# Routing work ahead of the finish in expert slots, and pieces of it at other places

**Trace summary.** The page is one execution under the profiler, slowest core; times in us unless marked ns, Lnnn a source line. Parts: engine busy times, 40 slices in busy tenths (PEclk is TensorE's granted clock), DMA queues, the critical chain, the costliest instruction groups (busy, mean ns, idle before and its releaser), DMA issues.

```text
span 875.6 us, 14518 instructions
## 1 busy us (share of the span) xinstructions
PE 816.5 (93%) x4760; PEld 474.1 (54%) x4760; DVE 580.6 (66%) x1371; ACT 487.9 (56%) x1099; POOL 341.4 (39%) x538
## 2 busy tenths in 40 slices
PE   7899999999999999999999977958979999999994
PEld 2334334334334334334334323847969999999993
DVE  2788888788788788788787893354573444444442
ACT  3276767767777777777777674423314444444441
POOL 2312215326226136045043143344374555555532
PEclk9699999999999999999999999979889999999997
DMA  4423122222231231332141248736444666666730
GB/s 133 110 81 90 49 75 74 98 76 71 98 91 56 97 103 50 110 110 68 49 122 63 109 170 326 265 103 242 151 151 167 221 214 222 215 224 214 198 118 1
DMA packets 62083, 113.45 MB, mean 130 GB/s; under 512 B 9711, under 2 KB 48371, under 8 KB 55987
## 3 DMA queue, kind: packets, MB, share of 16 engines
q1 hardware_dynamic: 56585, 97.70, 33.5%
q0 software_dynamic: 4992, 14.43, 5.7%
q10 hardware_dynamic: 432, 0.39, 0.2%
HBM read 74.34 MB, written 13.50 MB: 100 GB/s over the span
## 4 chain that ended last, share of the span: by engine, by line
PE 78%; DVE 10%; ACT 4%; POOL 3%; issue 3%; DMA 1%; SPq 0%; POOLq 0%; ACTq 0%; DVEq 0%
PE value_bank L545 13%; PE score_bank L531 12%; PE keyed_bank L538 11%; PE keyed_bank L744 7%; PE score_bank L744 7%; PE value_bank L754 7%; PE misc L754 6%; PE misc L485 6%; PE misc L494 3%; DVE row_max L1070 3%; PE misc L504 2%; ACT store L909 2%; PE misc L510 1%; PE misc L480 1%; DVE parts L1205 1%
## 5 line engine op out<-in xcount | busy, mean ns | idle before, releaser
L1070 DVE TENSOR_REDUCE row_max<-score_bank 128x1 f32<-128x512 f32 x512 | 335.5, 680 | 79.8 <-PE score_bank L531 76.8
L909 ACT ACTIVATE store<-keyed_bank 128x512 f32<-128x512 f32 x512 | 293.3, 599 | 153.8 <-PE keyed_bank L538 150.9
L531 PE MATMUL score_bank<-store 96*128 96x512 bf16 x512 | 198.7, 392 | 4.8 <-DVE row_max L1070 3.6
L538 PE MATMUL keyed_bank<-store 99*128 99x512 bf16 x512 | 195.7, 385 | 6.8 <-ACT store L909 5.0
L545 PE MATMUL value_bank<-store,values 128*32 128x512 f32 x1024 | 136.6, 608 | 0.1
L531 PEld LDWEIGHTS score_bank<-store 96*128 96x128 bf16 x512 | 49.8, 98 | 157.8 <-DVE row_max L1070 118.7
L538 PEld LDWEIGHTS keyed_bank<-store 99*128 99x128 bf16 x512 | 49.8, 98 | 92.8 <-ACT store L909 62.5
L959 ACT ACTIVATE store<-keyed_bank,wqkv_room 128x128 f32<-128x128 f32 x152 | 43.3, 368 | 93.4 <-PE keyed_bank L744 93.4
L959 ACT ACTIVATE store<-score_bank,wqkv_room 128x128 f32<-128x128 f32 x160 | 45.6, 367 | 80.8 <-PE score_bank L744 80.8
L1468 POOL TENSOR_TENSOR parts<-rest,parts 128x512 bf16<-128x512 f32 x32 | 37.0, 1157 | 104.8 <-ACT parts L872 103.6
L754 PE MATMUL value_bank<-store 128*128 x320 | 72.4, 379 | 0.0
(11 more groups left out here) (181 smaller groups left out, 1033.4 us busy)
## 6 DMA issues: line engine op xcount, KB each, us to landing
store<-w1t SPq DMA_DIRECT2D x26, 1024.0 KB, 6.0
store<-parts SPq DMA_DIRECT2D x189, 128.0 KB, 2.4
values<-w1t SPq DMA_DIRECT2D x13, 1024.0 KB, 6.0
rows_dram<-rows SPq DMA_DIRECT2D x8, 1024.0 KB, 4.5
store<-w2t SPq DMA_DIRECT2D x8, 1024.0 KB, 7.6
wqkv_room<-pack SPq DMA_DIRECT2D x39, 134.0 KB, 5.8
x_in<-x SPq DMA_DIRECT2D x8, 512.0 KB, 3.7
x_res<-x SPq DMA_DIRECT2D x8, 512.0 KB, 3.7
```

Of the source, the lines that this page charges most:

```text
L531: nc.tensor.matmul(score_bank[bank][:], QS[0:STACK, par, head, t * P:(t + 1) * P], KS[0:STACK, par, head, :], start=True, stop=True).then_ ...
L538: nc.tensor.matmul(keyed_bank[i % 2][:], KS[0:FULL, par, head, t * P:(t + 1) * P], QS[0:FULL, par, head, :], start=True, stop=True).then_i ...
L909: nc.scalar.activation(probs[:, g % 2, j, c, :], keyed_bank[i % 2][:], ACT.Exp).then_inc(s_exp, 1)
L1070: nc.vector.reduce_max(row_max[:, k, i:i + 1], score_bank[score_place(i)[0]][:], AX).then_inc(s_rowmax, 1)
```

**Old kernel.**

| What | Before |
|---|---|
| Median of 3 runs | 878.06 us |
| The profiled execution's own time | 877.45 us |
| Its span | 875.6 us |
| Mean granted TensorE clock | 0.968 |
| PE busy | 816.5 us (93%) |
| DVE busy | 580.6 us (66%) |
| ACT busy | 487.9 us (56%) |
| POOL busy | 341.4 us (39%) |
| Chain that ended last, by engine | PE 78%, DVE 10%, ACT 4%, POOL 3%, issue 3% |

**Task.**

```python
def _L0_attn_ref(x, Wq, Wk, Wv):          # B, S, D = 8, 512, 256; 16 heads of 16
    q, k, v = (heads of x @ Wq.T, x @ Wk.T, x @ Wv.T); q, k = _rope(q), _rope(k)
    scores = jnp.einsum('bhqd,bhkd->bhqk', q, k) / np.sqrt(HEAD_DIM)
    return jnp.einsum('bhqk,bhkd->bhqd', jax.nn.softmax(scores, axis=-1), v)   # as (B, S, D)

def _L0_ffn_ref(x, centroids, gamma, beta, W1, b1, W2, b2):   # 8 experts, hidden 1024
    feats = x.reshape(-1, x.shape[-1])
    expert = jnp.argmax(feats @ centroids.T, axis=1)
    alpha = sigmoid(sum(feats * centroids[expert]))
    # the sublayer of a token's expert: h = layernorm(x) * g + b
    # y = x + relu(h @ W1e.T + b1e) @ W2e.T + b2e
    return alpha * y + (1.0 - alpha) * feats

x = x + _layernorm(_L0_attn_ref(_layernorm(x), ...))
x = x + _layernorm(_L0_ffn_ref(_layernorm(x), ...))
```

**Modification.** In the slots, `dve_late` goes ahead of `dve_finish` on VectorE, and GpSimd's scales go ahead of its wait for the slot's moments. TensorE and ScalarE take the feature transposes, the expert scores and the found indices of the late routing at other slots or on the other side of the hidden pass. GpSimd's four products for the late one-hot matrices are split over two slots. In the last attention batch the row maxima of the last group, the residual with its statistics, and the early one-hot, placing and finding pieces move to other places. At the border of the stages the first token tile is transposed ahead of the last value sums, the second ahead of the first hidden pass.

```diff
--- before.py
+++ after.py
@@ -72,6 +72,7 @@
 OUT_BANK = (0, 1, 1, 1)
 MAX_BANK = (1, 0, 0, 0)
 X1_STATS_AT = ((10, 1), (10, 2), (10, 3), (11, 0))
+LAST_X1_STATS_AT = ((9, 2), (9, 3), (10, 0), (10, 1))
 LEAD = 24
 FIRST_MAX_AT = (2, 1)
 WARM = 18
@@ -660,6 +661,9 @@
                 pe_project(0, wk, 1, (0,))
             if at == (8, 0) and not last:
                 pe_project(0, wk, 1, (1,))
+            if at == (8, 0) and last:
+                pe.wait_ge(s_mrest, 4 * b + 3)
+                pe_max_job(pe, b, 3, 0)
             if at == (8, 2):
                 if last:
                     pe.wait_ge(s_attn, 4 * b)
@@ -667,11 +671,9 @@
                     pe.wait_ge(s_rest, 4 * (b + 1) + 3)
                 pe_out_job(pe, 4 * b, 1)
             if at == (9, 1):
-                if last:
-                    pe.wait_ge(s_mrest, 4 * b + 3)
-                else:
+                if not last:
                     pe.wait_ge(s_rest, 4 * (b + 1) + 4)
-                pe_max_job(pe, b, 3, 0)
+                    pe_max_job(pe, b, 3, 0)
             if at == (10, 0) and not last:
                 pe.wait_ge(s_attn, 4 * b + 1)
                 pe_values(1, 0, (0,))
@@ -691,7 +693,7 @@
             if at == (12, 3) and not last:
                 pe.wait_ge(s_v, 2 * (b + 1) + 2)
                 pe_max_job(pe, b + 1, 0, 0)
-            if at == (13, 2) and last:
+            if at == (12, 1) and last:
                 pe_found(pe, 0, score_bank[1])
             if at == (14, 0) and not first:
                 pe.wait_ge(s_feats, TILES * b)
@@ -758,26 +760,26 @@
 
         def pe_slot_step(pe, n):
             expert = expert_reg(pe, n)
+            if n == 4:
+                pe.wait_ge(s_fT, 2 * BATCHES - 1)
+                pe_feats_t(1, side_bank)
+            if n == 5:
+                pe.wait_ge(s_sc, BATCHES)
+                pe_expert_scores_t(side_bank)
+            if n == 6:
+                pe.wait_ge(s_scores, BATCHES)
+                pe_totals(pe, 1, side_bank)
+            if n == 12:
+                pe.wait_ge(s_counts, 4)
+                pe_found(pe, 1, side_bank)
+            if n + 1 < SLOTS:
+                pe_hidden(pe, n + 1)
             if n == 3:
                 pe.wait_ge(s_feats, TILES * BATCHES)
                 pe_feats_t(0)
             if n == 4:
                 pe.wait_ge(s_fT, 2 * BATCHES)
                 pe_expert_scores(side_bank)
-            if n == 6:
-                pe.wait_ge(s_scores, BATCHES)
-                pe_totals(pe, 1, side_bank)
-            if n == 10:
-                pe.wait_ge(s_counts, 4)
-                pe_found(pe, 1, side_bank)
-            if n + 1 < SLOTS:
-                pe_hidden(pe, n + 1)
-            if n == 3:
-                pe.wait_ge(s_fT, 2 * BATCHES - 1)
-                pe_feats_t(1, side_bank)
-            if n == 4:
-                pe.wait_ge(s_sc, BATCHES)
-                pe_expert_scores_t(side_bank)
             if n + 2 < SLOTS:
                 pe_tok_t(pe, n + 2)
             if n == 0:
@@ -816,17 +818,17 @@
                 for s in range(16):
                     pe_slot(pe, b, b % 2, s, first=(b == 0), last=(b == BATCHES - 1))
 
+            pe_tok_t(pe, 0)
             pe.wait_ge(s_attn, UNITS - 2)
             pe_out_job(pe, UNITS - 2, 1)
             pe.wait_ge(s_exp, 16 * UNITS)
             for t in range(TILES):
                 done = pe_values_sum(t, 1, 1, 3)
             done.then_inc(s_pv, 1)
-            pe_tok_t(pe, 0)
+            pe_tok_t(pe, 1)
             pe_hidden(pe, 0)
             pe.wait_ge(s_scores, BATCHES - 1)
             pe_out_job(pe, UNITS - 1, 0)
-            pe_tok_t(pe, 1)
             for n in range(SLOTS):
                 pe_slot_step(pe, n)
 
@@ -960,23 +962,23 @@
                                      ACT.Relu, bias=params_now[:, n % RING, col:col + 1]).then_inc(s_h, 1)
 
         def act_slot_step(act, n):
+            if n == 4:
+                act_feats_t(act, BATCHES - 1, 1, side_bank)
+            if n == 5:
+                act_scores_t(act, BATCHES - 1, side_bank)
+            if n + 1 < SLOTS:
+                act_hidden(act, n + 1)
             if n == 3:
                 act_feats_t(act, BATCHES - 1, 0)
             if n == 4:
                 act_scores(act, BATCHES - 1, side_bank)
-            if n + 1 < SLOTS:
-                act_hidden(act, n + 1)
-            if n == 3:
-                act_feats_t(act, BATCHES - 1, 1, side_bank)
-            if n == 4:
-                act_scores_t(act, BATCHES - 1, side_bank)
             if n + 2 < SLOTS:
                 act_tok_t(act, n + 2)
             if n == 8:
                 act.wait_ge(s_slot_eq, 2)
                 nc.scalar.activation(slot_hot[1][:, :, 0, :], slot_hot[1][:, :, 2, :], ACT.Identity,
                                      scale=cst[:, C_PART:C_PART + 1]).then_inc(s_hot_part, 1)
-            if n == 11:
+            if n == 13:
                 act_minus(act, 1)
 
         @block.scalar
@@ -1008,12 +1010,12 @@
             for s in range(16):
                 act_slot(act, 7, 1, s, last=True)
             act_out(act, UNITS - 2)
+            act_tok_t(act, 0)
             act.wait_ge(s_out_ps, UNITS - 1)
             act_out(act, UNITS - 1)
-            act_tok_t(act, 0)
+            act_tok_t(act, 1)
             act_minus(act, 0)
             act_hidden(act, 0)
-            act_tok_t(act, 1)
             for n in range(SLOTS):
                 act_slot_step(act, n)
 
@@ -1088,14 +1090,17 @@
             at = (s, c)
             if last:
                 dve_early(dve, at)
+            if last and at == (8, 1):
+                dve_max_part(dve, 4 * b + 3, 1, 0)
+                dve_max_rest(dve, 4 * b + 3, 1, 0)
             if first and at == (2, 2):
                 dve_max_part(dve, 1, 1, 0)
             if first and at == (2, 3):
                 dve_max_rest(dve, 1, 1, 0)
-            if at in MAX_AT and not (last and s == 13) and not (first and s == 1):
+            if at in MAX_AT and not (last and s > 8) and not (first and s == 1):
                 g = s // 4
                 dve_max_part(dve, 4 * b + g + 1, (g + 1) % 2, MAX_BANK[g])
-            if at in MAX_REST_AT and not (last and s == 13) and not (first and s == 1):
+            if at in MAX_REST_AT and not (last and s > 8) and not (first and s == 1):
                 g = s // 4
                 dve_max_rest(dve, 4 * b + g + 1, (g + 1) % 2, MAX_BANK[g])
             if at in INV_AT and not (first and s < 8):
@@ -1112,11 +1117,11 @@
                     dve_stats(1, c, attn[:, 1 - par, c, :], s_ast)
                 if at == (7, 0):
                     dve_moments(dve, 1, b - 1, s_ast, s_amom)
-                if at in X1_STATS_AT:
-                    t = X1_STATS_AT.index(at)
+                if at in (LAST_X1_STATS_AT if last else X1_STATS_AT):
+                    t = (LAST_X1_STATS_AT if last else X1_STATS_AT).index(at)
                     dve.wait_ge(s_x1, TILES * (b - 1) + t + 1)
                     dve_stats(2, t, rows[:, t, DIM:ROW], s_x1st)
-                if at == (11, 1):
+                if at == ((10, 1) if last else (11, 1)):
                     dve_moments(dve, 2, b - 1, s_x1st, s_x1mom)
             if b + 2 < BATCHES:
                 if at in X_STATS_AT:
@@ -1259,18 +1264,20 @@
                 dve.wait_ge(s_stack[1], 192 * BATCHES)
                 dve_slots(dve, 0)
                 dve_slot_eq(dve, 0)
+            if at == (8, 2):
                 step(dve, V.tensor_scalar(taken[:], slot_f[:, SPAN[0]], float(EARLY_SLOTS), None, ALU.is_lt))
                 V.tensor_scalar(slot_hot[0][:, :, 0, :], slot_hot[0][:, :, 2, :], cst[:, C_PART:C_PART + 1], None,
                                 ALU.mult).then_inc(s_hot_part, 1)
                 dve_experts(dve, 0, full_end)
-            if at in ((9, 3), (10, 1), (10, 2), (10, 3)):
-                i = ((9, 3), (10, 1), (10, 2), (10, 3)).index(at)
+            if at in ((10, 2), (10, 3), (11, 0), (11, 1)):
+                i = ((10, 2), (10, 3), (11, 0), (11, 1)).index(at)
+                dve.wait_ge(s_hot, 4)
                 dve_place_hot(0, range(6 * i, 6 * i + 6))
-            if at == (12, 0):
+            if at == (11, 3):
                 dve.wait_ge(s_scale[2], BATCHES - 1)
                 for t in range(TILES):
                     dve_normalise(2, t, rows[:, t, 0:DIM], rows[:, t, DIM:ROW], s_feats)
-            if at == (13, 2):
+            if at == (12, 2):
                 dve_found(dve, 0, score_bank[1])
 
         def dve_late_counts(dve):
@@ -1308,6 +1315,7 @@
         def dve_late(dve, n):
 
             if n == 0:
+                dve_alpha(dve, 0)
                 dve_inv(dve, UNITS - 1, 0)
                 dve_attn(dve, UNITS - 1, 0, 1, 3)
                 dve.wait_ge(s_attn, UNITS)
@@ -1345,11 +1353,12 @@
                 dve_late_counts(dve)
             if n == 7:
                 dve_late_places(dve)
-            if n in (8, 9):
```

(41 more changed lines are left out.)

**After the run.** New time over old: 0.974, so faster.

The changed kernel takes 855.13 us (median of 4 runs, 851.22 to 856.58); the kernel before takes 877.93 us beside it (4 runs, 877.56 to 878.41). The ratio is 0.974, with an interval of 0.9717 to 0.9763. The profiled execution took 856.58 us, with a span of 854.8 us and a mean granted clock of 0.977. It is the slowest of the four runs, so the traces differ by 20.8 us and the medians by 22.8.

What follows compares the result with a forecast made beforehand. TensorE was taken to set the slots' pace, with all gains on the path. Waits 17.8, clock 5.0, last batch 1.8 and early tile 1.0 make 25.6 us, less 1.5: 878.1 - 24.1 = 854.0 us, range 849 to 862.

Steps and rivals of the forecast that it cites:

- the waits of 10.3 us (feature rows) and 3.4 us (running counts): Early expert slots, TensorE: stops for rows VectorE normalises and for counts, 10.3 and 3.4 us, both expected to vanish.
- waits in the slots: Early expert slots, last two batches being routed: TensorE's stops of 10.3, 4.1 and 3.4 us, 17.8 us to be saved.
- the early first token tile: Work moved earlier by the change: expected to bring about 1 us more, given as an estimate.
- the last group's attention could start a slot earlier: VectorE in the slots: ready at about 549 us, begun near 560; routing ahead of the finish starts links up to a slot earlier.
- The clock term: Hidden passes after TensorE's stops: 5.00, 6.01 and 5.21 us instead of 3.73 at lower granted clock, 5.0 us to be saved.
- Less about 1.5 us for new short waits: Deduction from the summed gain of 25.6 us: about 1.5 us expected to return as new short waits.
- the 4.1 us stop for a token tile: TensorE at slot 11: stop following GpSimd's four one-hot products in one slot; splitting over two should leave token tiles on time.
- The wait of 1.82 us in the last batch should go: Last attention batch: TensorE's wait for the attention should go because normalisation is prepared earlier, 1.8 us in the sum.

**Why the prediction was right, and where its terms were off.**

**The main cause.** The kernel is 2.6% faster because TensorE stands far less in the first expert slots for the routing of the last two batches. Its waits there fell from 19.6 to 5.2 us, and the hidden passes that ran at a lower granted clock behind them went back from 5.00 and 6.01 us to 3.73 and 3.82. Three parts carry it, added one after the other to the kernel before: the routing piece ahead of the finish on VectorE alone gave 868.48 us, GpSimd's two scales ahead of its wait for the slot's moments 864.67, and TensorE's transposes of the feature rows one hidden pass later 859.03; the whole change measures 855.13 against 877.93. With the order on VectorE alone undone in the changed kernel it took 870.29 us. Against the kernel before, run beside each, the ratios are 0.9900, 0.9860, 0.9782 and 0.9740. The intervals of neighbours overlap except at the transposes, so what the scales and the last step are worth is read from the waits in the traces, not from the times.

**The forecast of 854.0 us, range 849 to 862, held.** The step that carried it was that the waits of 10.3 us (feature rows) and 3.4 us (running counts) would vanish. They did: 0.2 us and none. The wait for the counts hung on VectorE's order alone; it went with that change and came back, at 3.4 us, when only that was undone.

**That the total came so near is in part luck.** Of the forecast 24.1 us, waits in the slots were to give 17.8 less 1.5 = 16.3, slower work behind them 5.0, the last attention batch 1.8 and the early first token tile, at the border of the stages, 1.0. The two traces give 14.4, 6.0, -2.9 and 3.25, together 20.8 us; the medians differ by 22.8, as the profiled execution of the changed kernel was its slowest. The two terms in the slots are close. Of the other two one has the wrong sign, and the errors of the terms partly cancel.

**The wait for feature rows needed all three parts.** The argument was that the last group's attention could start a slot earlier on VectorE. It did, but with that alone the wait fell only to 7.7 us. VectorE takes the token tile of a later slot ahead of the routing piece, and this tile needs a root from GpSimd, whose queue first did a scale of 2.1 us. With the scales moved, VectorE's wait for the root fell from 4.00 to 1.65 us, and TensorE's wait to 3.5. The transposes one hidden pass of 3.73 us later covered the rest. The prediction named all three parts but gave them no sizes. Their shares depend on the order in which one adds them: VectorE's order was worth about 9 us alone (ratio 0.9900) and about 14 us as the last part (0.9904 against 0.9740). Alone it took 2.6 us from the wait for feature rows and all 3.4 from the wait for the counts, but the stop for the token tile grew by 1.6, and GpSimd's scales still held the rows. As the last part, with the scales out of the way, it took 7.1 and 3.4 us.

**The clock term was sound in size.** 5.0 us were counted for three long hidden passes. In the changed kernel those passes take 3.73, 3.82 and 3.73 us; a pass of 4.98 us elsewhere, behind the wait of 3.35 us, gives 1.25 us back. The prediction had left out a second product of 5.14 us behind the stop for the token tile, at a granted clock of 0.68 from 644.6 to 650.0 us; in the changed kernel it takes 3.62, which makes up for that. Between 575 and 590 us the granted clock was 0.66 before and 1.00 after, so the mean of the stretch before lay between the two levels of 1.2 and 2.4 GHz; in it TensorE had stood until 583.15 us, at the end of its 10.3 us.

**"Less about 1.5 us for new short waits" was too little.** There are 0.73 and 0.88 us for token tiles and 3.35 us at the matmuls that find the late tokens. At these TensorE had waited 1.8 us before, which the prediction did not count, so with 0.2 us left for the feature rows 3.4 us are new. The prediction held that the 4.1 us stop for a token tile followed GpSimd's four products in one slot, and that spread over two they would leave the token tiles on time. They nearly do, but the division gains no time: with all four products in one slot the kernel took 854.50 us. The stop in the kernel before came from another queue order: the products stood ahead of the gather and root of the token tile on GpSimd, and VectorE waited 4.92 us for that root. In the changed kernel they stand behind both and cost in another way. While the products run, a VectorE instruction of the finish is held, 3.44 us for two and 6.07 us for four, where it takes 0.48 alone. VectorE is then late by about as much either way, its turn with 16 placements takes 8.05 us (token tiles at 638.09 and 646.14) against TensorE's 7.25 us a slot, and TensorE waits for it mostly at one place. Where the products still stood one slot earlier and ahead of the gather, with the orders on VectorE and GpSimd and the later transposes in place, the wait for the token tile was 6.1 us. So doing the products, the placing and the finding later is worth about 3 us by the traces: the waits fell from 6.1 + 0.4 to 1.6 + 3.3 us, by 1.6, and the slow work behind them from 2.8 us too much (a second product of 6.41 us instead of 3.62) to 1.25. No run changed these places alone, so this share is argued and not tested.

**"The wait of 1.82 us in the last batch should go" failed as a gain.** The wait went, but the attention output before the last value sums starts at 542.18 us instead of 539.28. The matmuls that find the early tokens now stand ahead of their operands: they waited 1.09 us and then took 3.94 us for 24 matmuls, at the pace of VectorE's placing, where they had taken 1.29 with all operands there. For the row maxima, asked for earlier as well, TensorE waited 1.90 us. VectorE was late with the placing because GpSimd ran its residual and its products without a break for 6.1 us, and one VectorE instruction lasted just as long. With the pieces of the last batch put back that output came 2.87 us earlier by the trace. The step that failed is that the pieces were taken as a gain by TensorE's own wait alone, without asking when the inputs of the moved pieces are ready.

**"About 1 us" for the early first token tile was too small.** The border, from that output to the second product of slot 0, went from 15.45 to 12.20 us: the first two hidden passes no longer wait for ScalarE (1.20 and 1.36 us), and the tile's transposes fill a gap. But the two errors belong together. With the last batch as before the first token tile is late by 2.08 us, and only 1.19 of the 2.87 us reach slot 0. By the medians (853.16 us, ratio 0.9738 against 0.9740) that net cost is not shown.

**Held by the other engine.** The Trainium skill says in "SBUF — State Buffer", section "Who interferes with whom", that a VectorE instruction with two SBUF inputs contends with a GpSimd instruction that reads SBUF. The trace agrees: the finish's second instruction, both inputs in SBUF, ran 3.44 us beside GpSimd's products and 0.48 alone. No run here tells which condition of that section holds for the instruction of 6.12 us, whose input is one tensor.

**What to carry to other kernels.**

An in-order queue makes a piece of work as late as the latest wait ahead of it. Follow a late result back through every queue that it crosses, and move it ahead of the waits in all of them: here one queue alone gave 9 of 23 us. Before a piece is moved forward on the engine that consumes it, read when its last operand is written; a matmul ahead of its operands blocks everything behind it. Where an engine is late as a whole, dividing the work that delays it may only change where the others pay, as with the four products here; count the waits over the whole stretch, not at one place.

**What was not expected of the hardware.**

- A VectorE instruction can be held over several GpSimd instructions in a row: 3.44 us beside two, 6.07 us beside four, 6.12 us for 17 elements per partition beside eight. It ended with the last of them and did not get through between them. That is not always so: with the four products one slot earlier, two other instructions of VectorE took 1.47 us each beside them (0.41 and 0.42 alone), about one product's time, and came through while the products still ran. No run shows what decides between the two.
- Executions differ at the start: the first output transpose of the first batch came at 75.86 us in the changed kernel, 74.48 us with the undivided products and 73.62 us with the last batch put back, though that stretch is the same program. Most of it arises at the first projection: the same 16 matmuls took 8.88 us in the changed kernel and 7.41 with the last batch put back, at a granted clock of 0.83 and 1.00 from 13 to 23 us. Differences of 2 us are read better between two marks of one trace than from two totals.
